# Layer 0's first operand loaded first, in two halves and two buffers; one staging area for two weights; ACT's copies with bias dropped

## What was changed

- SyncE loads tile 0's `xa` and `x0` ahead of everything, by rows and in two halves of the seven products; w0, biases and the identity go through ACT's queue.
- `xa` and `x0` have two buffers; the load of tile 1 follows W1's on the queue, and a load for tile i waits for layer 0 of tile i-2.
- W1 and W2 share one staging area; each part of W2 is loaded when the low part of W1 has been formed. POOL forms four of W1's five low parts.
- DVE forms all seven products of tile 0, and PE takes each as it is ready. ACT runs a square root on constants early, and spreads W1's rounding between the steps of the first norm.
- ACT's copies `u1` and `u2` (sum plus bias) are gone: squares take the bias themselves, column sums read `acc12` or `scaled`, and 16 times the bias is added in the output. `turn` in layer 2 waits for the low half, the square and the column sum of layer 1.

```diff
-ROUND2_AT = [2, 4, 6, 8, 10]
-LOW2_AT = [14, 22, 28, 38, 66]
+ROUND2_AT = [10, 12, 14, 16, 18]
+LOW2_AT = [43, 51, 59, 67, 75]
+POOL_LOW1 = (1, 2, 3, 4)
+FIRST_Z0_DVE_AT = {24: 0, 28: 1, 32: 2, 36: 3}
...
+FIRST_SPLIT = 4
...
+        def load_first(sp):
+
+            for r in range(PER_K):
+                sp.dma_start(xa[0][r * FIELDS:(r + 1) * FIELDS, :],
+                             bass.AP(x2.tensor, 0, [[NROWS, FIELDS], [1, ROWS]])).then_inc(xa_loaded, 16)
+            for h, (a, b) in enumerate(((0, FIRST_SPLIT), (FIRST_SPLIT, K0))):
+                for r in range(PER_K):
+                    n = len(range(r, SHIFTS, PER_K)[a:b])
+                    sp.dma_start(x0[0][r * FIELDS:(r + 1) * FIELDS, a:a + n, :],
+                                 bass.AP(x2.tensor, (r + PER_K * a) * NROWS,
+                                         [[NROWS, FIELDS], [PER_K * NROWS, n], [1, ROWS]])
+                                 ).then_inc(first_loaded[h], 16)
...
+            load_first(sp)
...
+            load_weights(0, w1, 0)
             load_xrow(sp, 0, 0)
-            sp.dma_start(identity[:], eye).then_inc(identity_loaded, 16)
-            load_weights(1, w2)
+            for n in range(1, len(PARTS)):
+                load_weights(0, w1, n)
+            load_x0(sp, 1)
+            for n in range(len(PARTS)):
+                wait_low(sp, 0, n)
+                load_weights(1, w2, n)
...
-                sp.wait_ge(acc0_ready, i)
+                sp.wait_ge(acc0_ready, i - 1)
                 load_x0(sp, i)
...
-            pool.wait_ge(x0_loaded, X0_DMAS)
-            for j in Z0_POOL_AT.values():
-                product0(nc.gpsimd, POOL, j)
+            for n in POOL_LOW1:
+                low_weights(pool, nc.gpsimd, POOL, 0, n)
...
-                wait(act, summed[1], i)
                 wait(act, pl_ready[1], i * 2 + h - 1)
-                wait(act, sq_ready, evac_no(1, i - 1) + 1 if not isinstance(i, int) or i > 0 else 0)
-                nc.scalar.activation(u1[:, cols], acc12[:, cols], ACT.Identity, bias=bias[:, 1:2]
-                                     ).then_inc(u1_ready, 1)
                 nc.scalar.activation(ph[1][:, cols], acc12[:, cols], ACT.Identity, bias=bias[:, 1:2]
                                      ).then_inc(ph_ready[1], 1)
 
             def square1(i, e):
-                act.wait_ge(u1_ready, i * 2 + 2)
+                act.wait_ge(turned, i * PAIRS + 2)
+                act.wait_ge(pl_ready[1], i * 2 + 2)
                 wait(act, ssq_ready, e)
-                nc.scalar.activation(sq[:], u1[:], ACT.Square).then_inc(sq_ready, 1)
+                nc.scalar.activation(sq[:], acc12[:], ACT.Square, bias=bias[:, 1:2]).then_inc(sq_ready, 1)
 
             def square2(i, e):
                 act.wait_ge(scaled_ready, i + 1)
-                wait(act, summed[2], i)
-                nc.scalar.activation(u2[:], sq[:], ACT.Identity, bias=bias[:, 2:3]).then_inc(u2_ready, 1)
-                nc.scalar.activation(sq[:], sq[:], ACT.Square, bias=bias[:, 2:3]).then_inc(sq_ready, 1)
+                wait(act, ssq_ready, e)
+                nc.scalar.activation(sq[:], scaled[:], ACT.Square, bias=bias[:, 2:3]).then_inc(sq_ready, 1)
...
+            act.wait_ge(ones_set, 1)
+            nc.scalar.activation(root[:], ones[:, 0:TB], ACT.Sqrt)
             act.wait_ge(bias_loaded, 48)
-            for n in range(len(PARTS)):
-                round_weights(0, n)
+            round_weights(0, 0)
             square0(0, 0)
+            round_weights(0, 1)
             square_root(0)
+            round_weights(0, 2)
             high0(0)
+            round_weights(0, 3)
+            round_weights(0, 4)
...
-            dve.wait_ge(x0_loaded, X0_DMAS)
-            for j in Z0_DVE_AT.values():
-                product0(nc.vector, DVE, j)
...
+            dve.wait_ge(xa_loaded, PER_K * 16)
+            for j in range(K0):
+                if j in (0, FIRST_SPLIT):
+                    dve.wait_ge(first_loaded[j // FIRST_SPLIT], PER_K * 16)
+                product0(nc.vector, DVE, 0, j, xa[0])
+            low_weights(dve, nc.vector, DVE, 0, 0)
...
             divide(0, 0)
+            low0(0)
             column_sum(0, 0)
-            low0(0)
...
                 if layer == 1:
                     wait(pe, scaled_ready, i)
                 else:
-                    pe.wait_ge(ph_ready[1], i * 2 + h + 1)
+                    pe.wait_ge(pl_ready[1], i * 2 + 2)
+                    pe.wait_ge(sq_ready, evac_no(1, i, last) + 1)
+                    pe.wait_ge(summed[1], i + 1)
```

More of the change, by code:

```diff
@@ L109, in cin @@
         products = sb("products", [128, PRODUCT_SLOTS, ROWS])
-        u1 = sb("u1", [128, ROWS])
-        u2 = sb("u2", [128, ROWS])
+        scaled = sb("scaled", [128, ROWS])
         sq = sb("sq", [128, ROWS])
@@ L116, in cin @@
         identity = sb("identity", [128, 128])
-        xa = sb("xa", [128, ROWS])
-        x0 = sb("x0", [128, K0, ROWS])
+        xa = [sb(f"xa{b}", [128, ROWS]) for b in range(2)]
+        x0 = [sb(f"x0_{b}", [128, K0, ROWS]) for b in range(2)]
         w0s = sb("w0s", [128, K0, UNITS])
         w0t = sb("w0t", [128, K0, UNITS])
-        ws = sb("ws", [128, 2, FIELDS, UNITS])
+        ws = sb("ws", [128, FIELDS, UNITS])
         wh = sb("wh", [128, 2, FIELDS, UNITS], f32r)
@@ L124, in cin @@
         bias = sb("bias", [128, 3])
+        bias_sum = sb("bias_sum", [128, 3])
         ones = sb("ones", [128, 128])
@@ L140, in cin @@
         PART_OF = [n for n, (a, b) in enumerate(PARTS) for _ in range(a, b)]
-        x0_loaded = sem("x0_loaded")
+        first_loaded = [sem("x0_loaded0_low"), sem("x0_loaded0_high")]
+        xa_loaded = sem("xa_loaded")
+        x0_loaded = [sem("x0_loaded_even"), sem("x0_loaded_odd")]
         xrow_loaded = [sem("xrow_loaded1"), sem("xrow_loaded2")]
@@ L151, in cin @@
         wh_ready = sem("wh_ready")
-        wl_ready = sem("wl_ready")
+        wl_ready = [sem("wl_dve"), sem("wl_pool")]
         z0_ready = [sem("z0_dve"), sem("z0_pool")]
@@ L162, in cin @@
         sq_ready = sem("sq_ready")
-        u1_ready = sem("u1_ready")
-        u2_ready = sem("u2_ready")
+        bias_sum_ready = sem("bias_sum_ready")
         prev0_ready = sem("prev0_ready")
@@ L196, in macs_by, with wait_x0 @@
             return mac_no(i, v, min((g + 1) * GROUP, FIELDS))
+        def load_first(sp):
[9 more added lines that the diff above has]
+                                 ).then_inc(first_loaded[h], 16)
         def load_x0(sp, i):
-            col = i * ROWS
-            sp.dma_start(xa[0:PER_K * FIELDS, :],
-                         bass.AP(x2.tensor, col, [[0, PER_K], [NROWS, FIELDS], [1, ROWS]])).then_inc(x0_loaded, 16)
+            b, col = i % 2, i * ROWS
+            sp.dma_start(xa[b][0:PER_K * FIELDS, :],
+                         bass.AP(x2.tensor, col, [[0, PER_K], [NROWS, FIELDS], [1, ROWS]])).then_inc(x0_loaded[b], 16)
             for r in range(PER_K):
                 n = len(range(r, SHIFTS, PER_K))
-                sp.dma_start(x0[r * FIELDS:(r + 1) * FIELDS, 0:n, :],
+                sp.dma_start(x0[b][r * FIELDS:(r + 1) * FIELDS, 0:n, :],
                              bass.AP(x2.tensor, r * NROWS + col,
-                                     [[NROWS, FIELDS], [PER_K * NROWS, n], [1, ROWS]])).then_inc(x0_loaded, 16)
+                                     [[NROWS, FIELDS], [PER_K * NROWS, n], [1, ROWS]])).then_inc(x0_loaded[b], 16)
         X0_DMAS = (1 + PER_K) * 16
+        def wait_x0(eng, i):
+            eng.wait_ge(x0_loaded[i % 2], (i // 2 + i % 2) * X0_DMAS)
         def load_xrow(sp, k, i):
@@ L222, in cin, with wait_low, load_weights @@
         block = ctx.enter_context(nc.Block())
+        def wait_low(eng, k, n):
+            if k == 0 and n in POOL_LOW1:
+                eng.wait_ge(wl_ready[POOL], POOL_LOW1.index(n) + 1)
+            else:
+                eng.wait_ge(wl_ready[DVE], n + 1 if k == 0 else len(PARTS) - len(POOL_LOW1) + n + 1)
         @block.sync
         def _(sp):
[L226 to L245, removed]
-            load_xrow(sp, 0, 0)
-            sp.dma_start(identity[:], eye).then_inc(identity_loaded, 16)
-            load_weights(1, w2)
+            load_first(sp)
+            def load_weights(k, w, n):
+                a, b = PARTS[n]
+                sp.dma_start(ws[:, a:b, :], w[:, a:b, :]).then_inc(ws_loaded[k][n], 16)
+            load_weights(0, w1, 0)
+            load_xrow(sp, 0, 0)
+            for n in range(1, len(PARTS)):
[4 more added lines that the diff above has]
+                load_weights(1, w2, n)
             def next_x0(i):
-                sp.wait_ge(acc0_ready, i)
+                sp.wait_ge(acc0_ready, i - 1)
                 load_x0(sp, i)
@@ L257, in tile @@
                     store(sp, 0, 0, 0)
-                    next_x0(1)
+                    load_xrow(sp, 1, 0)
+                    next_x0(2)
                 if not first:
@@ L261, in tile @@
```

(102 more changed lines are left out.)

## What the kernel has to compute

```python
prev = x
for k in range(3):
    z = jnp.einsum('bmd,bhd->bdmh', x, prev).reshape(b, D, m * h)
    t = jnp.transpose(jnp.einsum('bdc,co->bdo', z, ws[k]) + bs[k], (0, 2, 1))
    t = t / jnp.sqrt(jnp.sum(t * t, axis=(-2, -1), keepdims=True))
    logit.append(t)
    prev = t
return jnp.sum(jnp.concatenate(logit, axis=1), axis=-1)
```

## Where the time went without the edit

| | us |
|---|---|
| median of 3 runs | 2038.4 (2037.92 to 2038.47) |
| the profiled execution | 2039.68 |
| its span in the profile | 2037.9 |
| PE busy | 1977.1 (97%) |
| DVE busy | 1741.2 (85%) |
| POOL busy | 1632.5 (80%) |
| ACT busy | 1584.6 (78%) |

### One profiled run, no edit

One profiled execution on the slowest core, in us unless ns is written; L12 is line 12 of the kernel. 1 busy time (PEld: TensorE's weight loads), 2 busy tenths in 40 slices (PEclk: granted clock), 3 DMA queues, 4 the chain that ended last, 5 costly groups with the idle time before them and its releaser, 6 DMA issues.

```text
span 2037.9 us, 34374 instructions
## 1 busy us (share of the span) xinstructions
PE 1977.1 (97%) x8576; PEld 1563.8 (77%) x8576; DVE 1741.2 (85%) x6061; ACT 1584.6 (78%) x5419; POOL 1632.5 (80%) x997
## 2 busy tenths in 40 slices
PE   3799999999999999999999999999999999999997
PEld 1578877778877778777788777788777788777786
DVE  3789888889888899888899888898888898888887
ACT  1678877788777788777788777788777888777886
POOL 1688788888888888888888888887888887888887
PEclk9899999999999999999999999999999999999998
DMA  6101111011111011111011111011111011110100
GB/s 174 42 19 41 41 40 41 19 26 41 41 40 40 9 37 41 41 40 38 6 42 41 41 39 32 12 41 41 40 41 23 22 41 41 40 41 15 30 5 2
DMA packets 56890, 73.64 MB, mean 36 GB/s; under 512 B 16865, under 2 KB 26706, under 8 KB 56690
## 3 DMA queue, kind: packets, MB, share of 16 engines
q1 hardware_dynamic: 56690, 71.44, 15.0%
HBM read 69.86 MB, written 1.57 MB: 35 GB/s over the span
## 4 chain that ended last, share of the span: by engine, by line
PE 91%; ACT 5%; DMA 2%; issue 1%; POOL 1%; DVE 1%; SPq 0%; POOLq 0%; ACTq 0%; DVEq 0%
PE inner L689 27%; PE inner L691 26%; PE inner L690 26%; PE acc L641 9%; ACT products L397 3%; DMA x<-x 2%; PE acc L661 1%; ACT sq L367 1%; PE norms L649 1%; POOL wide L306 1%; ACT u L366 0%; DVE x L286 0%; POOL wide L317 0%; SPq L205 0%; SPq L201 0%
## 5 line engine op out<-in xcount | busy, mean ns | idle before, releaser
L397 ACT ACTIVATE products<-inner,xrow 128x128 f32<-128x128 f32 x4992 | 1424.6, 374 | 380.8 <-PE inner L691 372.3
L572 DVE SCALAR_TENSOR_TENSOR part<-inner,xrow,part 128x128 f32<-128x128 f32 x4608 | 1307.8, 342 | 163.7 <-PE inner L691 156.9
L689 PE MATMUL inner<-wh,ph 128*128 128x512 f32 (+1 forms) x2560 | 1094.6, 428 | 17.8 <-ACT products L397 9.6
L306 POOL TENSOR_TENSOR wide<-wide,products 128x1024 f32<-128x1024 f32 (+1 forms) x384 | 887.1, 2310 | 196.7 <-ACT products L397 186.8
L691 PE MATMUL inner<-wh,pl 128*128 128x512 f32 (+1 forms) x2560 | 990.2, 387 | 0.0
L690 PE MATMUL inner<-wl,ph 128*128 128x512 f32 (+1 forms) x2560 | 988.9, 386 | 0.0
L689 PEld LDWEIGHTS inner<-wh,ph 128*128 128x128 f32 x2560 | 482.1, 188 | 164.6 <-DVE part L572 36.9
L690 PEld LDWEIGHTS inner<-wl,ph 128*128 128x128 f32 x2560 | 482.9, 189 | 132.0 <-issue 52.2
L691 PEld LDWEIGHTS inner<-wh,pl 128*128 128x128 f32 x2560 | 481.3, 188 | 93.2
L306 POOL TENSOR_TENSOR wide<-products 128x1024 f32<-128x1024 f32 x128 | 306.9, 2398 | 151.4 <-ACT products L397 151.3
L641 PE MATMUL acc<-x,w0s 117*128 117x512 f32 (+1 forms) x448 | 231.1, 599 | 28.4 <-DVE x L286 28.4
(11 more groups left out here) (36 smaller groups left out, 628.8 us busy)
## 6 DMA issues: line engine op xcount, KB each, us to landing
x<-x SPq DMA_DIRECT2D x64, 546.0 KB
x<-x SPq DMA_DIRECT2D x32, 468.0 KB
xa<-x SPq DMA_DIRECT2D x32, 234.0 KB
xrow<-xr SPq DMA_DIRECT2D x64, 78.0 KB, 8.0
ws<-w SPq DMA_DIRECT2D x8, 512.0 KB, 15.3
out<-outb SPq DMA_DIRECT2D x96, 16.0 KB, 1.4
ws<-w SPq DMA_DIRECT2D x2, 448.0 KB, 14.9
w0s<-w0a SPq DMA_DIRECT2D x1, 351.0 KB
```

The lines of the kernel that those rows point to most:

```text
L306: nc.gpsimd.tensor_tensor(wide[:, 0:n], before, product_pair(v, q)[:, 0:n], ALU.add).then_inc(adds, 1)
L397: ins = nc.scalar.activation(products[:, n % PRODUCT_SLOTS, cols], inner[POOL][n % ODD_SLOTS][:, cols], ACT.Copy, scale=xrow[layer - 1][:, ...
L572: ins = nc.vector.scalar_tensor_tensor(to, source, scalar, sum_, ALU.mult, ALU.add)
L689: nc.tensor.matmul(to, ph[k][:, rows], high, start=True, stop=False)
```

## Timing with the edit

Faster: a run takes 1.4% less time than it did.

| | before, us | after, us |
|---|---|---|
| median | 2038.16 (4 runs, 2037.47 to 2038.47) | 2008.82 (4 runs, 2008.32 to 2009.31) |
| span in the profile | 2037.9 | 2007.0 |
| PE busy | 1977.1 (97%) | 1968.5 (98%) |
| ACT busy | 1584.6 | 1546.5 |

The ratio of the times is 0.9856 (95% interval 0.9839 to 0.9874): 29.3 us less. The spans differ by 30.9 us, as the profiled execution of the kernel before, at 2039.68 us, lay 1.5 above the median.

What follows compares the result with a forecast made beforehand. TensorE binds mid-run (busy 61.50 of a tile's 61.59 us); the change acts at the ends and once per tile behind ACT. 2038.4 - 13 (start) - 10 (operand) - 9 (steady) - 0.6 (tail) = about 2006 us, range 1997 to 2016.

Steps and rivals of the forecast that it cites:

- the three places of gain: The start, tile 1's operand and the steady tiles: forecast to take off 13, 10 and 9 us.
- The start: Before the first inner sums: x0 issued first, PE begins after half a product; sums near 31 instead of 43.7, 13 us less.
- PE's beginning near 16 us: First layer-0 pass: xa, first half and w0, about 1.9 MB at 193 GB/s, need some 10 us; before, 28.4 us.
- The layer-0 pass, put at 10 us: PE's first layer-0 pass in tile 0: expected to begin near 16 and end near 26 us; 9.1 us long before.
- The early table load: At the start: ACT's first table load was to leave the path; no size of its own given.
- The column sum: At the start: it was to leave the path along with the table load; no size of its own given.
- Tile 1's operand: Load from 45.2 us, ACT waiting 10.7, PE stopped 9.6; with a second buffer it starts behind W1, 10 us less.
- The 2 us of waiting left in the forecast: Wait for tile 1's operand expected to remain, from ACT's 10.7 us before.
- Steady tiles: ACT's copies hold PE's next weights 0.5 us in 32 of 34 times; without u2, 0.3 us a tile, 9 off.
- two copies: In steady tiles: u, then sq on ACT, said to hold PE's next weights for 0.5 us.
- The tail: End of the run: forecast to lose 0.6 us.
- the other side: Layer 1's square and PE's turn wait longer: 1.1 us in 32 tiles, 35 us back, 2041 us; slower 0.03.

## Afterwards

### Why the prediction was right, and which of its terms were mis-sized

It forecast 2006 us (1997 to 2016) for a measured 2008.8. The direction, the range and the three places of gain held; two of the terms were out by 3 us each, in opposite directions, and a third by 2. That the sum came within 2.8 us is luck in so far as the first two cancelled.

**The main cause.** Tile 1's operand reached ACT at 38.8 us instead of 58.6, so PE did not stop in tile 0, and tile 1's first layer-0 pass came at 51.1 us instead of 73.8: 22.7 us of the 30.9 by which the profiled spans differ. With that load alone put back behind the first store the kernel took 2025.2 us, 16.4 more, and that pass came at 68.1 us; with the load made to wait only for layer 0 of tile 0, as a single buffer would, 2019.9 us, 11.0 more. The other 5.7 of the 22.7 us stay with the load behind the store: the earlier start is left as their source, but no run put it back by itself. Nearly all the rest is the copy u2: with it alone put back the kernel took 2017.8 us, 8.9 more, 7.2 of them between the last layer-0 passes of tiles 1 and 31 and 1.0 behind.

**The start, forecast at 13 us less, gave 9.7.** The failed step is PE's beginning near 16 us, on the ground that 1.9 MB at 193 GB/s need 10 us. PE began at 20.7, 4.7 us later, because w0 came last, at 18.8 us. By then the engines had moved 3.8 MB (201 GB/s in 18.75 us): the rest of the operand and parts of W1 ran beside w0, which comes on ACT's queue. With w0 at the head of SyncE's queue it had landed at 7.5 us and PE began at 15.6. The layer-0 pass, put at 10 us, took 8.1, which gave back 1.9 of the 4.7. The Trainium skill, "DMA: Bandwidth & Descriptors", section "Issuing engines are not separate DMA queues", says that transfers from different engines end up on the same 16 DMA engines and interleave; the trace agrees: the last w0 transfer took 15.6 us from its issue on ACT's queue, with the engines 0.92 busy up to then. The early table load (ACT's load ahead of its first square root), which the prediction took off the path, saved only 0.1 us: from the start of the first square to the first square root 2.0 us passed before and 1.9 after. The 1.28 us load had been hidden behind the square sum and the feature sum. The column sum, which the prediction also took off the path, gave 0.8: from the start of the high half to the first inner sum 2.3 us passed before and 1.4 after.

**Tile 1's operand, forecast at 10 us less, gave 13.0.** The gain was where it was expected, but the forecast laid the load's late start, at 45.2 us, to the single buffer alone. Layer 0 had freed that buffer at 37.5 us; SyncE held the load behind the first store. Of the 16.4 us that both cost together, the buffer accounts for 11.0 and the place for 5.4. The 2 us of waiting left in the forecast were 0.6, and PE did not stop for the operand, so it did not restart slowly behind it either.

**What the sum had wrong in kind.** It added the start and the operand as two independent terms. They are coupled. With w0's loads moved to the head of SyncE's queue PE reached its first inner sums 4.7 us earlier than after the change, and the kernel took 2012.1 us, 3.3 more: ACT had tile 1's operand at 39.7 us instead of 38.8, PE stopped 5.0 us for it, and the way from the first inner sum to tile 1's first layer-0 pass grew by 8.1 us. In the four profiles in which PE stopped for 5.0 us or more, that pass came 14.7 to 15.2 us after ACT had that operand; in the three where it stopped for under 1 us, 12.2 or 12.3. So an earlier start takes away from the second term, and the later one here left it room: the terms' errors, 3.3 too much and 3.0 too little, are not independent.

**Steady tiles, forecast at 9 us less, gave 7.2.** The cause was right: with u2 put back alone the stretch between the last layer-0 passes of tiles 1 and 31 took 1847.83 us, as before, instead of 1840.64; with the two u1 copies put back alone, 1840.44, though ACT was busier by 15 us. (Of the "two copies" that the prediction names only u2 is one; the other is the square, which stays.) The size was 0.24 us a tile instead of 0.3. The weights had waited 0.5 us a tile, but a part of that was hidden under the matmul before, and a part returns: the feature sum's load, which ACT's delay had covered, now waits for DVE's square sum by up to 0.3 us, and its matmuls were busy for 30.5 us in that stretch instead of 27.4.

**The tail, forecast at 0.6, gave 1.2; the other side did not come.** The square of layer 1 and PE's turn have new waits on DVE and ACT, and the prediction priced them at 35 us if they held PE. In the steady stretch after the change PE is busy for 1840.64 of 1840.64 us, and none of the waits of PE and its loads there is one of `turn`. Of the tail's 1.2 us, u2 alone accounts for 1.0.

### What to carry to other kernels

When the start-up is bound by transfers, write down by when each operand is wanted, the second tile's too, and look at which arrives last: making the first result earlier is worth only as much as the next operand follows. Freed time on an engine off the path was worth here what an unbroken run of its work had delayed, and not its sum; look for the instruction that stands in a row with another between two things that the bottleneck waits for. Check a new prefetch by undoing its place and its buffer separately: here they were 5.4 and 11.0 of 16.4 us. And a busy share near 100% does not show that nothing is left: 4.5 of the 7.2 us gained in the steady tiles were counted as busy time before.

### What the runs showed of the hardware that was not expected

SyncE itself was held while it issued: the three transfers of tile 1's operand took 11.25 us to issue behind W1's parts, against 1.60 us where the queue was empty. The first two rows are of after, the third, by itself, of the kernel before (start, us, engine, line, transfer, count):

```profile
8.40 0.86 SPq L218 DMA_DIRECT2D xa<-x  x1
9.30 11.25 SPq L222 DMA_DIRECT2D x<-x  x3
```

```profile
44.22 1.60 SPq L205 DMA_DIRECT2D x<-x  x3
```

A PE that has stopped for long pays beyond the stop. With w0's loads at the head of SyncE's queue it stopped for 5.0 us, and behind that its passes took 0.63 us again instead of 0.39 (start, us, engine, line, operation, and in brackets the idle time before it):

```profile
35.54 0.39 PE L740 MATMUL inner<-wh,ph 128*128 128x512 f32 x1
41.37 0.79 PE L740 MATMUL inner<-wh,ph 128*128 128x512 f32 x1 [4.99 <-ACT products L432]
42.82 0.63 PE L740 MATMUL inner<-wh,ph 128*128 128x512 f32 x1
```

The granted clock from the first inner sum to tile 1's first layer-0 pass was 0.78 there, against 0.89 in the changed kernel, where PE did not stop within it; the same 66 or 67 matmuls were busy for 19.89 us and 16.72. A stop of 0.9 us, with u2's copy put back, left the passes at 0.39 to 0.40 us.
